# A band product moved behind the second value products, and its copy two exponentials later

**Profiler page.** How to read it: one execution, slowest core, us unless ns; L and a number is a source line. 1 busy time by engine, 2 the same in 40 slices (tenths; PEclk the granted TensorE clock), 3 DMA queues, 4 the chain that set the end, 5 groups by cost and what they waited for, 6 DMA issues and landing times.

```text
span 652.9 us, 13322 instructions
## 1 busy us (share of the span) xinstructions
PE 556.5 (85%) x3993; PEld 434.1 (66%) x3993; DVE 446.8 (68%) x1599; ACT 364.7 (56%) x1028; POOL 296.0 (45%) x346
## 2 busy tenths in 40 slices
PE   4768398988999998999898999878999869999970
PEld 3537287876677775667676677656767658879860
DVE  5777276745887755877856867863777865876862
ACT  5354275644877645876535785523785535656640
POOL 6456336004366541655541645435464443045624
PEclk9868699989999999999999999989999998999995
DMA  8544354214777306756107766004876401234432
GB/s 279 197 146 130 82 180 131 75 48 144 220 205 209 93 22 178 225 160 184 44 24 207 205 161 184 29 17 142 227 196 179 114 19 51 74 105 107 130 106 68
DMA packets 112581, 86.48 MB, mean 132 GB/s; under 512 B 8640, under 2 KB 109024, under 8 KB 112512
## 3 DMA queue, kind: packets, MB, share of 16 engines
q1 hardware_dynamic: 108416, 77.23, 41.7%
q0 software_dynamic: 4096, 8.40, 4.4%
HBM read 50.97 MB, written 34.64 MB: 131 GB/s over the span
## 4 chain that ended last, share of the span: by engine, by line
PE 42%; DVE 18%; ACT 8%; issue 8%; DMA 3%; POOL 2%; POOLq 0%; DVEq 0%; ACTq 0%; SPq 0%
PE bank L1557 6%; ACT work L817 5%; PE bank L1547 5%; PE bank L1568 5%; DVE work L1160 3%; PE bank L1538 3%; PE bank L1316 3%; PE bank L1318 2%; PE bank L1317 2%; DVE work L1189 2%; DMA skew<-es 2%; PE bank L1410 2%; PE bank L1422 2%; PE bank L1407 2%; PE bank L1408 2%
## 5 line engine op out<-in xcount | busy, mean ns | idle before, releaser
L574 POOL TENSOR_TENSOR work<-work,rsum 128x512 f32<-128x512 f32 x128 | 132.3, 1042 | 155.4 <-DVE rsum L1164 146.6
L817 ACT ACTIVATE work<-work,nmx 128x256 f32<-128x256 f32 x256 | 127.2, 498 | 75.7 <-DVE nmx L1189 49.8
L1160 DVE COPY work<-bank 128x512 f32<-128x512 f32 x128 | 86.6, 682 | 34.3 <-PE bank L1547 34.1
L1189 DVE CUSTOM_DVE_ANT_0 work<-bank,wide 128x256 f32<-128x256 f32 x256 | 93.0, 419 | 4.2 <-issue 3.8
L1557 PE MATMUL bank<-work,vt 128*64 128x128 f32 x1024 | 77.6, 282 | 11.2 <-DVE work L1160 10.7
L1557 PEld LDWEIGHTS bank<-work,vt 128*64 128x64 f32 x1024 | 54.0, 136 | 42.5 <-issue 22.3
L1538 PE MATMUL bank<-kt,qt 64*128 64x256 f32 x512 | 72.6, 402 | 3.7 <-DVE qt L1110 3.7
L1547 PE MATMUL bank<-ident,work 128*128 128x128 f32 x512 | 69.8, 278 | 1.3 <-DVE vt L1154 1.3
L1547 PEld LDWEIGHTS bank<-ident,work 128*128 128x128 f32 x512 | 55.9, 141 | 10.3 <-issue 3.8
L1052 DVE TENSOR_TENSOR work<-bank,work 128x256 f32<-128x256 f32 x99 | 41.2, 417 | 27.8 <-ACT work L714 25.6
L1538 PEld LDWEIGHTS bank<-kt,qt 64*128 64x128 f32 x512 | 44.4, 186 | 20.9 <-issue 17.9
(11 more groups left out here) (223 smaller groups left out, 1260.4 us busy)
## 6 DMA issues: line engine op xcount, KB each, us to landing
wide<-skew SPq DMA_DIRECT2D x64, 512.0 KB, 5.0
skew<-es SPq DMA_DIRECT2D x64, 256.0 KB, 4.2
es<-xs SPq DMA_DIRECT2D x47, 128.0 KB, 2.5
ys<-work SPq DMA_DIRECT2D x47, 128.0 KB, 1.8
skew<-kt SPq DMA_DIRECT2D x4, 512.0 KB, 3.2
xs<-work SPq DMA_DIRECT2D x1, 1984.0 KB, 7.6
xs<-work SPq DMA_DIRECT2D x2, 960.0 KB, 6.1
x<-in_L_attn_X SPq DMA_DIRECT2D x4, 256.0 KB, 3.6
```

The costliest lines, as they stand in the source:

```text
L574: nc.gpsimd.tensor_tensor(pn_s[p % 4].rearrange("p (h c) -> p h c", h=2), ex_s[p % 4].rearrange("p (h c) -> p h c", h=2), ri, ALU.mult).th ...
L817: nc.scalar.activation(ex_s[n // 2 % 4][:, 256 * (i % 2):256 * (i % 2) + 256], lg_s[i], ACT.Exp, bias=nmx[:, n:n + 1], scale=-1.0, accum_o ...
L1160: v.tensor_copy(pt_s[p % 2], ptb[p % 2][:, :]).then_inc(pt_done, 1)
L1189: v.tensor_tensor_reduce(out=lg_s[i], in0=bank[2 * (s % 2) + i % 2][:, 256 * (i // 2):256 * (i // 2) + 256], in1=wide[:, s % 4, 256 * i:25 ...
```

**Old kernel.**

- median of 3 runs: 653.82 us (652.39 to 655.0)
- profiled execution: 654.74 us, its span 652.9 us
- TensorE matmuls busy: 556.5 us, 85%
- VectorE, ScalarE, GpSimd busy: 446.8, 364.7, 296.0 us
- chain that ended last: TensorE 42%, VectorE 18%, ScalarE 8%, issue 8%
- granted TensorE clock, mean: 0.947

**Task.**

```python
x = x + 0.5 * _L0_ffn_ref(_layernorm(x), ...)
x = x + _L0_attn_ref(_layernorm(x), ...)
x = x + 0.5 * _L0_ffn_ref(_layernorm(x), ...)
# in the attention, per head, for keys 0 to 127 places back:
R = X @ Wr + br                                  # 10 numbers per head and token
extra = einsum('bhtn,ntp->bhtp', R, D_ntT)       # the band: bias by distance
logits = Q @ K.T / sqrt(dq) + mask + extra
A = softmax(logits) @ V
out = A @ Wproj + bproj
```

**Patch.** In the late steps from step 2 on, TensorE computes the band product after the second value product of the step instead of between the two, and ScalarE copies it out after the third exponential instead of after the first. Steps 0 and 1 and the steps that are not late stay as they were. The number and sizes of all instructions stay the same.

```diff
                             if (s == 1 and i == 1) or (s >= 2 and s + 4 < NQ and late(g, s)
-                                                       and i == 0):
+                                                       and i == 2):
                                 e_out(g, s + 4)
...
                     if s >= LAG:
                         av(g, p0)
-                    if s + 4 < NQ and late(g, s):
+                    if s < LAG:
                         e_mm(g, s + 4)
                     if s >= NQ and g + 1 < NGROUP:
                         qk(g + 1, 2 * (s - NQ) + 1)
                     if s >= LAG:
                         av(g, p0 + 1)
+                    if s >= LAG and s + 4 < NQ and late(g, s):
+                        e_mm(g, s + 4)
```

More of the change, by code:

```diff
@@ L819, in attention @@
                                                  accum_out=sums[:, n:n + 1]).then_inc(p_ready, 1)
-                            if (s == 1 and i == 1) or (s >= 2 and s + 4 < NQ and late(g, s) and i == 0):
+                            if (s == 1 and i == 1) or (s >= 2 and s + 4 < NQ and late(g, s) and i == 2):
                                 e_out(g, s + 4)
```

**Estimate beforehand.** The prediction took TensorE and its fixed order of work, with its waits for the shared bank, to bind the kernel. Its terms summed as 653.8 + 6.0 + 1.2 - 1.4 = 659.6 us, range 656.3 to 662.5.

**After the run.** Change in run time: +1.5%.

The change made the kernel slower: 664.47 us median against 654.05 us, a ratio of 1.0149 with a 95% interval of 1.0120 to 1.0177, or 9.7 us more (7.8 to 11.6).

A forecast was written before the change was run, and what follows sets the result against it.

The forecast's parts named there:

- main mechanism: Late steps: whatever uses the shared bank next waits on TensorE for ScalarE's copy, which comes two exponentials, 1.0 us, later.
- Two small terms: Late steps: 1.2 us lost as next band products wait for the copy, against 1.4 us of TensorE waits saved.
- the six waits: Step 8 transposes and step 11 projection, three groups: each wait for the copy grows by 1.0 us, 6.0 us in all.
- The saving: Late steps: band product behind the second value products saves at most 1.4 us, three waits for the VectorE addition.
- waits of the next steps' band products: After step 5 of three groups and step 8 of the first: 0.6 us waits, half hidden, 4 x 0.3 = 1.2 us.
- The forecast's other side: Late steps: first pair's sums 0.6 us earlier pull VectorE and GpSimd forward, offsetting longer waits; about 653.5 us; no separate chance.

**Why the prediction was partly right.**

The direction and the main mechanism were right, the size too small: a loss of 5.8 us was forecast (659.6 us, at most 662.5) and the kernel took 664.47 us, 9.7 us more than before (timed a second time 661.88 us, 6.5 us more). Two small terms were wrong by 2.1 us together, and TensorE's clock had no term at all.

**Main cause, as forecast.** ScalarE copies the band out of the shared bank two exponentials later, and TensorE, which needs the bank next (for transposes in step 8, for the projection in step 11), stands until that copy is done. With the late copy alone, the product in its old place, the kernel took 661.69 us (before, on the same chip, 654.83 us) and the attention steps, measured between the starts of their scores in the traces, lost 7.7 us, the same as with the whole change. With the product moved alone, its copy early, it took 657.12 us and the steps lost 2.6 us: ScalarE then waited up to 0.38 us for the product, a cost that the late copy hides. With product and copy put back only in the six places where another use of the bank follows in the same step, the time was 656.87 us against 654.75 us before, a ratio of 1.0017 (0.9987 to 1.0047). With the copy one exponential later instead of two, steps 8 and 11 of a group lost 0.46 and 0.49 us instead of 0.95 and 0.99. The Trainium skill, in the table that opens "TensorE: Matmul & The Clock Gate", says that ScalarE's queue is strictly first in, first out. The trace agrees: in step 8 of the second group the band's product was finished at 296.33 us and its copy started at 296.96, behind the third exponential.

**Right: the six waits** in step 8 and step 11 of the last three groups. They were put at 1.0 us each, 6.0 us. Measured: 0.95 us behind each step 8 and 0.99 behind each step 11, 5.8 us.

**The step that failed: the two small terms.** The forecast set 1.2 us, for waits of the band products in the steps that follow, against 1.4 us of waits that the product's new place would save.
- The saving was nil. TensorE's 1.4 us of waits for the VectorE addition are the same in both kernels. They were taken to be in the late steps, but they stand between the groups, where the first band product of a group follows the last projection of the group before. The kernel before shows it at the start of the third group:

```profile
341.22 0.29 DVE L1097 TENSOR_TENSOR x<-bank,x 128x128 f32<-128x128 f32 x1 [0.61 <-PE bank L1568]
...
341.65 0.47 PE L1466 MATMUL bank<-b_mix,rs 128*128 128x512 f32 x1 [0.47 <-DVE x L1097]
```

- The waits of the next steps' band products cost 1.9 us, not 1.2, and in part at other places than named. Named were step 5 of three groups and step 8 of the first, 0.3 us each. In the second and third groups step 5 lost 0.67 us and gave all of it back by step 8; in the first 0.87 us stayed, 0.51 of step 5 and 0.36 of step 8. Step 9, which the forecast left out, cost 0.35 us in each of three groups: 0.87 + 1.05 = 1.9 us. With product and copy back in their old places in steps 8 and 11, just these 1.9 us were left.

With both terms right the sum is 5.8 + 1.9 = 7.7 us, or 661.5 us from the forecast's 653.8, inside its range. The second timing, 6.5 us more (3.9 to 9.1), agrees with that; the first, 9.7 us, lies 2 us above it.

**Missed: the clock, about 1.5 us where it fell.** The forecast had no term for TensorE's clock. In the second trace of the whole change the granted clock fell from its full level of 2.4 GHz to 1.2 GHz in step 11 of the second group, behind a wait of 1.81 us for the late copy; the projection took 3.23 us instead of 1.95, and the steps lost 9.3 us in place of 7.7. With the copy late only in steps 8 and 11 it fell at the same place, behind a wait of 1.65 us. Over all traces it fell behind two of the twelve waits of 1.65 to 1.81 us ahead of the projection of step 11, and behind none of the twelve of 0.67 to 1.32 us there in the four kernels with shorter waits. So the late copy's longer wait goes with a fall now and then; two cases do not prove more.

In the first trace of the whole change it fell between the second and third groups, behind a wait of 1.42 us for a copy that the change does not touch, and that boundary lost 1.75 us. This fall is not shown to come from the change: at the boundaries of all traces the same wait was between 1.10 and 1.67 us, and the clock held behind all the others. Also, one trace's clock is no clean measure of a difference. In every trace, that of before too, the clock was at 1.2 GHz for a stretch between the third and fourth groups, at a wait of 4.4 us for VectorE; it lasted 6.8 us before the change and about 3.4 us after, and that boundary was 0.6 us shorter.

The Trainium skill, "TensorE: Matmul & The Clock Gate", Part 1, puts it as "the default state is throttled, and activity releases the throttle". The trace agrees: after the wait of 1.65 us TensorE was busy 3.84 of 3.90 us at 0.56 granted, and the next stretch was granted in full.

One trace of each kernel does not tell how often the clock falls in the timed runs, so its share of the 9.7 us stays open, as does the difference of the two timings (9.7 and 6.5 us, whose intervals overlap). The attention's start, 2.1 us later in the first trace of the whole change than before, lay anywhere from 162.8 to 167.0 us in the other kernels' traces, and is not put down to the change.

**The forecast's other side did not come.** The first pair's sums do come earlier: in step 8 of the second group VectorE's reciprocal of them started 2.86 us after the scores did, 3.36 us before the change. But VectorE's next piece, the copy of the transposed probabilities, needs TensorE, and its wait rose from 0.63 to 2.09 us; over the kernel VectorE's waits for TensorE before this copy rose from 34.1 to 42.9 us. Time won on ScalarE and VectorE turned into a wait for an engine that stood for the late copy.

**What to carry to other kernels.**

When one buffer serves several users in turn, the copy that empties it belongs as early in its engine's order as its data allow: where the next user followed at once, each 0.5 us piece of work put ahead of the copy was paid almost in full by the engine that claims the buffer. Before a wait is counted as saved, find it in the timeline: a total by line says neither in which stage the wait is nor that the change touches it. And a cost in one step isn't yet a cost of the kernel: read the distance between repeated marks, step by step, to see what is given back (0.67 us in step 5) and what stays.

**What the runs showed of the hardware.**

In the attention steps TensorE's clock fell from 2.4 to 1.2 GHz behind two of twelve waits of 1.65 to 1.81 us ahead of the projection, and behind none of twelve waits of 0.67 to 1.32 us at the same place. Between groups it fell behind one wait of 1.42 us and held behind one of 1.67 us, so the length of the wait alone did not decide. Where it fell behind 1.65 us, the next 3.9 us had 0.56 granted, and a wait that had grown by 1.0 us cost 2.6 us in that step. A release by ScalarE's copy reached TensorE's next matmul 0.14 us after the copy's end in step 8.
